# Peaks summed on TensorE, r_lo earlier, seven PSUM banks, adjacency loads released from the left scores

## The edit

The peaks of the first x chunk and of the weights go across partitions by a TensorE product with a matrix of ones (a sum in place of a maximum) instead of a GpSimd reduction; RDOWN is adapted. The weights load in two pieces. Zero products run before and between these sums. The r tiles turn over seven banks, the small weights come after tile 3, and r_lo of the first tiles stands ahead of the small split and of the last x_lo on VectorE; some small columns move to ScalarE or to a later place. GpSimd issues adjacency loads 4 and up behind the shift and no longer waits for sl_ready; it keeps one load more in flight.

```diff
...
 MAX = bass.bass_isa.ReduceOp.max
+ADD = bass.bass_isa.ReduceOp.add
 
...
 NC = len(CUT) - 1
+SMALL_AFTER = 3
 S6_AFTER = 8
-ROW_AFTER = 10
-WARM = 16
+COLS_AFTER = 5
+EXPO_AFTER = 7
+ROW_AFTER = 11
+WARM = 12
+BRIDGE = 5
 LEAD = 8
...
 XTOP = 2.0 ** 14
-RDOWN = 2.0 ** -21
+RDOWN = 2.0 ** -14
 TINY = 1e-30
...
         warm = sb("warm", [P, IB], F16)
+        ones = sb("ones", [P, P], F32)
         w_f = sb("w_f", [P, KT, 2 * D], F32)
...
         peaks_x = sb("peaks_x", [P, NC], F32)
-        peaks_w = sb("peaks_w", [P, 2], F32)
+        peaks_w = sb("peaks_w", [P, KT + 1], F32)
         top_x = sb("top_x", [P, NC + 1], F32)
...
         halfpow = sb("halfpow", [P, IT], F32)
-        u_f = sb("u_f", [P, JT, 2], F32)
         sl_wide = sb("sl_wide", [P, N], F32)
...
         v_loaded = sem("v_loaded")
-        w_loaded = sem("w_loaded")
+        w_loaded = [sem(f"w_loaded{k}") for k in range(KT)]
         misc_loaded = sem("misc_loaded")
...
         warm_set = sem("warm_set")
+        ones_set = sem("ones_set")
+        r_low_cols = sem("r_low_cols")
+        rscale_set = sem("rscale_set")
+        sums_kept = sem("sums_kept")
         rows_loaded = sem("rows_loaded")
...
         top_6_done = sem("top_6_done")
-        top_x_done = sem("top_x_done")
+        top_x_done = [sem(f"top_x_done{c}") for c in range(NC)]
         dve_step = sem("dve_step")
...
 
-        r_banks = [*att, *gcn[2:]]
+        r_banks = [att[0], att[1], gcn[0], gcn[2], gcn[3], att[2], att[3]]
+        sum_x, sum_w = gcn[2][:, 0:1], gcn[3][:, 0:1]
+        v_cols = gcn[1][:, 0:2 * KT]
+        sl_turn = gcn[1][0:JT, 0:P]
 
...
                 nc.gpsimd.partition_all_reduce(top_x[:, c:c + 1], peaks_x[:, c:c + 1], P,
-                                               MAXABS).then_inc(top_x_done, 1)
-
-            pool.wait_ge(peak_w_done, 1)
-            nc.gpsimd.partition_all_reduce(top_w[:, 0:1], peaks_w[:, 0:1], P, MAXABS).then_inc(top_w_done, 1)
-            top_of_x(0)
+                                               MAXABS).then_inc(top_x_done[c], 1)
+
             top_of_x(1)
...
             top_of_x(3)
+            load_adj(1)
             pool.wait_ge(peak_6_done, 1)
-            nc.gpsimd.partition_all_reduce(top_w[:, 1:2], peaks_w[:, 1:2], P, MAXABS).then_inc(top_6_done, 1)
-            load_adj(1)
+            nc.gpsimd.partition_all_reduce(top_w[:, 1:2], peaks_w[:, KT:KT + 1], P, ADD).then_inc(top_6_done, 1)
             load_adj(2)
...
             nc.gpsimd.partition_all_reduce(shift[:], nsr_top[:], P, MAX).then_inc(shift_done, 1)
-            landed(2)
-            pool.wait_ge(sl_ready[0], 16)
             for n in range(4, NB * NG):
                 load_adj(n)
-                landed(n - 1)
-            landed(NB * NG - 1)
+                landed(n - 2)
+            for n in range(NB * NG - 2, NB * NG):
+                landed(n)
             pool.wait_ge(misc_loaded, 16 * 3)
...
 
-            act.dma_start(w_f[:], w_rhs).then_inc(w_loaded, 16)
-            sum_of_x(0)
+            for k in range(KT):
+                act.dma_start(w_f[:, k, :], w_rhs[:, k, :]).then_inc(w_loaded[k], 16)
             act.wait_ge(scale_w_set, 1)
...
             act.wait_ge(v_done, 1)
-            nc.scalar.copy(w6[:, :, 4:6], gcn[0][:, 0:2 * KT].rearrange("p (k c) -> p k c", k=KT))\
-              .then_inc(v_copied, 1)
-            x_high(3)
+            nc.scalar.copy(w6[:, :, 4:6], v_cols.rearrange("p (k c) -> p k c", k=KT)).then_inc(v_copied, 1)
 
...
                 nc.scalar.activation(halves(r_hi, t), r_bank(t), ACT.Copy, scale=down(t)).then_inc(rh_done, 1)
-                if t == S6_AFTER + 2:
+                if t == 1:
+                    x_high(3)
+                if t == COLS_AFTER + 1:
+                    act.wait_ge(rscale_set, 1)
+                    act.wait_ge(s6_copied, NC)
+                    nc.scalar.activation(r_hi[:, :, G0 + D:G0 + D + 2], s6[:, :, 0:2], ACT.Copy,
+                                         scale=rscale[:]).then_inc(r_cols, 1)
+                if t == EXPO_AFTER + 1:
                     act.wait_ge(expo_set, 1)
...
                     act.wait_ge(sl_turned, 1)
-                    nc.scalar.copy(sl_rows[:], gcn[0][0:JT, 0:P]).then_inc(sl_in_rows, 1)
+                    nc.scalar.copy(sl_rows[:], sl_turn).then_inc(sl_in_rows, 1)
             act.wait_ge(sl_ready[0], 16)
...
 
+            nc.vector.memset(ones[:], 1.0).then_inc(ones_set, 1)
             nc.vector.memset(warm[:], 0.0).then_inc(warm_set, 1)
...
             def scale_of_x(c):
-                dve.wait_ge(top_x_done, c + 1)
-                scale_of(scale_x[:, c:c + 1], top_x[:, c:c + 1]).then_inc(scale_x_set[c], 1)
+                dve.wait_ge(top_x_done[c], 1)
+                scale_of(scale_x[:, c:c + 1], top_x[:, c:c + 1] if c else sum_x).then_inc(scale_x_set[c], 1)
+
+            def peak_of_w(k):
+                dve.wait_ge(w_loaded[k], 16)
+                nc.vector.tensor_reduce(peaks_w[:, k:k + 1], w_f[:, k, :], AX.X, ALU.max,
+                                        apply_absolute_value=True).then_inc(peak_w_done, 1)
 
...
 
-            dve.wait_ge(w_loaded, 16)
-            nc.vector.tensor_reduce(peaks_w[:, 0:1], w_f[:], AX.XY, ALU.max,
-                                    apply_absolute_value=True).then_inc(peak_w_done, 1)
+            peak_of_w(0)
+            peak_of_x(0)
+            peak_of_w(1)
             scale_of_x(0)
+            dve.wait_ge(top_w_done, 1)
+            scale_of(scale_w[:, 0:1], sum_w).then_inc(scale_w_set, 1)
             dve.wait_ge(scale_x_set[0], 1)
...
                                     ALU.mult).then_inc(xh_done[0], 1)
-            dve.wait_ge(top_w_done, 1)
-            scale_of(scale_w[:, 0:1], top_w[:, 0:1]).then_inc(scale_w_set, 1)
             w_low(0)
...
             peak_of_x(2)
+            nc.vector.tensor_copy(top_x[:, 0:1], sum_x)
+            nc.vector.tensor_copy(top_w[:, 0:1], sum_w).then_inc(sums_kept, 1)
+            dve.wait_ge(sums_kept, 1)
             x_low(1)
             scale_of_x(2)
-            x_low(2)
             scale_of_x(3)
...
                                     ALU.mult).then_inc(r_down_set, 1)
-            x_low(3)
-            dve.wait_ge(v_loaded, 16 * 3)
-            dve.wait_ge(v_copied, 1)
-            nc.vector.tensor_reduce(peaks_w[:, 1:2], w6[:], AX.XY, ALU.max,
-                                    apply_absolute_value=True).then_inc(peak_6_done, 1)
-            dve.wait_ge(top_6_done, 1)
-            link(scale_of(scale_w[:, 1:2], top_w[:, 1:2]))
-            link(nc.vector.tensor_scalar(w6_hi, w6[:], scale_w[:, 1:2], None, ALU.mult))
-            nc.vector.scalar_tensor_tensor(out=w6_lo, in0=w6[:], scalar=scale_w[:, 1:2], in1=w6_hi,
-                                           op0=ALU.mult, op1=ALU.subtract).then_inc(w6_split, 1)
-            nc.vector.tensor_scalar(unscale[:], top_x[:, NC:NC + 1], top_w[:, 0:1], UNSCALE, ALU.mult, ALU.mult)
-            nc.vector.tensor_scalar(unscale_z[:], top_x[:, NC:NC + 1], top_w[:, 1:2], UNSCALE, ALU.mult, ALU.mult)
-            nc.vector.tensor_scalar(unscale6[:], top_x[:, 0:NC], top_w[:, 1:2], 1.0 / (XTOP * XTOP), ALU.mult,
-                                    ALU.mult)
-            link(nc.vector.tensor_scalar(rscale[:], scale_x[:, NC:NC + 1], scale_w[:, 1:2], RDOWN, ALU.mult, ALU.mult))
+            x_low(2)
+
+            def small_peak():
+                dve.wait_ge(v_loaded, 16 * 3)
+                dve.wait_ge(v_copied, 1)
+                nc.vector.tensor_reduce(peaks_w[:, KT:KT + 1], w6[:], AX.XY, ALU.max,
+                                        apply_absolute_value=True).then_inc(peak_6_done, 1)
+
+            def small_split():
+                dve.wait_ge(top_6_done, 1)
+                link(scale_of(scale_w[:, 1:2], top_w[:, 1:2]))
+                link(nc.vector.tensor_scalar(w6_hi, w6[:], scale_w[:, 1:2], None, ALU.mult))
+                nc.vector.scalar_tensor_tensor(out=w6_lo, in0=w6[:], scalar=scale_w[:, 1:2], in1=w6_hi,
+                                               op0=ALU.mult, op1=ALU.subtract).then_inc(w6_split, 1)
+                nc.vector.tensor_scalar(rscale[:], scale_x[:, NC:NC + 1], scale_w[:, 1:2], RDOWN, ALU.mult,
+                                        ALU.mult).then_inc(rscale_set, 1)
+                link(nc.vector.tensor_scalar(unscale6[:], top_x[:, 0:NC], top_w[:, 1:2], 1.0 / (XTOP * XTOP),
+                                             ALU.mult, ALU.mult))
 
...
                 nc.vector.tensor_reduce(nsr_top[:], nsr[:], AX.X, ALU.max).then_inc(nsr_top_done, 1)
-                link(nc.vector.tensor_scalar(u_f[:], s6[:, :, 0:2], rscale[:], None, ALU.mult))
-                link(nc.vector.tensor_copy(r_hi[:, :, G0 + D:G0 + D + 2], u_f[:]))
-                nc.vector.tensor_tensor(r_lo[:, :, G0 + D:G0 + D + 2], u_f[:], r_hi[:, :, G0 + D:G0 + D + 2],
-                                        ALU.subtract).then_inc(r_cols, 1)
-                dve.wait_ge(misc_loaded, 16 * 3)
```

(63 more changed lines are left out.)

## The computation

```python
def layer(x, adj, W_sa, a_sa, W_gcnb, b_gcnb, Wa, ba, Wb, bb):   # x 2048x256, adj 2048x2048 of 0 and 1
    type_sum = adj @ x
    attn_a = sigmoid(concatenate([type_sum, x], axis=1) @ Wa.T + ba)
    attn_b = sigmoid(concatenate([type_sum, x], axis=1) @ Wb.T + bb)
    h = x @ W_sa
    scores = (h @ a_sa[0, :256])[:, None] + (h @ a_sa[0, 256:])[None, :]
    e = where(adj != 0, exp(-leaky_relu(scores, 0.01)), 0.0)
    x_a = (e / (sum(e, axis=1, keepdims=True) + 1e-05)) @ h
    x_b = adj @ (x @ W_gcnb) + b_gcnb
    return sigmoid(attn_a * x_a + attn_b * x_b)
out = layernorm(x + layer(x, adj, ...))
```

## Where the time went without the edit

| | |
|---|---|
| time, median of 3 | 192.81 us (191.83 to 194.65) |
| profiled execution, its own time | 192.92 us |
| its span | 190.9 us |
| TensorE (PE) busy | 174.0 us, 91% |
| VectorE (DVE) busy | 144.6 us, 76% |
| ScalarE (ACT) busy | 119.4 us, 63% |
| GpSimd (POOL) busy | 19.9 us, 10% |
| chain that ended last | PE 79%, DVE 7%, ACT 4%, issue 4%, DMA 3% |

### Profiler output for the unedited kernel

How to read it: one execution, slowest core, us unless ns; L and a number is a source line. 1 busy time by engine, 2 the same in 40 slices (tenths; PEclk the granted TensorE clock), 3 DMA queues, 4 the chain that set the end, 5 groups by cost and what they waited for, 6 DMA issues and landing times.

```text
span 190.9 us, 4046 instructions
## 1 busy us (share of the span) xinstructions
PE 174.0 (91%) x1465; PEld 139.0 (73%) x1465; DVE 144.6 (76%) x306; ACT 119.4 (63%) x206; POOL 19.9 (10%) x34
## 2 busy tenths in 40 slices
PE   7439849999999999999999999999999999999960
PEld 2115315448888888788888888888888888888850
DVE  0267786968999557097997877889968497999783
ACT  2146634359994474676954979497295949908331
POOL 0014030002122122000004000000400000040121
PEclk9958978999999999999999999999999999999995
DMA  5935069038999999884000200000020000002011
GB/s 163 391 93 91 19 107 217 10 109 208 181 169 185 173 198 161 167 278 165 0 5 0 110 0 0 0 0 0 0 110 3 0 0 3 2 0 88 27 55 55
DMA packets 5646, 16.92 MB, mean 89 GB/s; under 512 B 1264, under 2 KB 2048, under 8 KB 5504
## 3 DMA queue, kind: packets, MB, share of 16 engines
q0 software_dynamic: 2304, 8.39, 24.9%
q1 hardware_dynamic: 3184, 7.82, 11.5%
q10 hardware_dynamic: 144, 0.52, 0.9%
HBM read 23.01 MB, written 2.11 MB: 132 GB/s over the span
## 4 chain that ended last, share of the span: by engine, by line
PE 79%; DVE 7%; ACT 4%; issue 4%; DMA 3%; POOL 1%; POOLq 0%; DVEq 0%
PE gcn L871 14%; PE gcn L873 14%; PE att L881 14%; PE att L883 14%; PE att L887 14%; PE att L812 6%; DMA w_f<-in_w 3%; ACT r_hi L387 2%; PE gcn L812 1%; DVE x_parts L513 1%; ACT x_parts L361 1%; ACT w_hi L373 1%; DVE peaks_w L541 1%; POOL top_x L304 1%; ACT x_parts L366 1%
## 5 line engine op out<-in xcount | busy, mean ns | idle before, releaser
L881 PE MATMUL att<-r_hi,f_hi 128*128 128x257 f16 x256 | 61.5, 273 | 0.0
L883 PE MATMUL att<-r_lo,f_hi 128*128 128x256 f16 x256 | 61.4, 272 | 0.0
L871 PE MATMUL gcn<-r_hi,adj 128*128 128x258 f16 x256 | 60.0, 273 | 0.3 <-ACT x_parts L403 0.3
L873 PE MATMUL gcn<-r_lo,adj 128*128 128x258 f16 x256 | 59.8, 272 | 0.0
L487 DVE SCALAR_TENSOR_TENSOR f<-f,cap,adj 128x512 f32<-128x512 f32 x64 | 45.2, 746 | 17.6 <-ACT f L342 17.2
L887 PE MATMUL att<-r_hi,f_lo 128*128 128x257 f16 x256 | 44.4, 273 | 0.0
L496 DVE TENSOR_TENSOR f_lo<-f,f_hi 128x1024 f16<-128x1024 f32 x32 | 39.0, 1220 | 5.0 <-ACT f_hi L349 4.3
L342 ACT ACTIVATE f<-sl_wide,expo_b 128x512 f32<-128x512 f32 (+1 forms) x64 | 42.4, 713 | 0.0
L349 ACT CAST f_hi<-f 128x1024 f16<-128x1024 f32 x32 | 33.1, 1035 | 11.1 <-PE att L887 6.8
L871 PEld LDWEIGHTS gcn<-r_hi,adj 128*128 128x128 f16 (+1 forms) x256 | 24.9, 97 | 4.0 <-issue 0.6
L887 PEld LDWEIGHTS att<-r_hi,f_lo 128*128 128x128 f16 x256 | 24.9, 97 | 3.5 <-DVE f_lo L496 0.3
(11 more groups left out here) (107 smaller groups left out, 136.8 us busy)
## 6 DMA issues: line engine op xcount, KB each, us to landing
adj<-in_adjT POOLq DMA_DIRECT2D x16, 512.0 KB, 5.3
x_r<-in_xrows SPq DMA_DIRECT2D x1, 2048.0 KB, 7.7
out_dram<-x_r SPq DMA_DIRECT2D x3, 512.0 KB, 2.7
x_t<-in_xT SPq DMA_DIRECT2D x2, 512.0 KB, 6.7
sl_wide<-sl_dram SPq DMA_DIRECT2D x1, 768.0 KB, 5.1
x_t<-in_xT SPq DMA_DIRECT2D x1, 640.0 KB, 8.2
w_f<-in_w ACTq DMA_DIRECT2D x1, 512.0 KB, 5.2
out_dram<-x_r SPq DMA_DIRECT2D x4, 128.0 KB, 1.8
```

What stands on the lines that cost most here:

```text
L871: nc.tensor.matmul(gcn[it][:, 0:GC], a, r_hi[:, jt, G0:RC], start=(jt == 0), stop=False, skip_group_check=True)
L873: return nc.tensor.matmul(gcn[it][:, 0:GC], a, r_lo[:, jt, G0:RC], start=False, stop=(jt == JT - 1), skip_group_check=True)
L881: nc.tensor.matmul(att[it][:, 0:HC], f, r_hi[:, jt, 0:HC], start=(jt == 0), stop=False, skip_group_check=True)
L883: nc.tensor.matmul(att[it][:, 0:D], f, r_lo[:, jt, 0:D], start=False, stop=False, skip_group_check=True)
```

## Forecast, written ahead of the run

The prediction took a chain through all engines to bound the kernel ahead of the main loop, TensorE behind it. An opening gain of 6.3 us less a 0.8 us wait gave 5.5 us off 192.8: 187.3 us, range 184.4 to 190.4.

## Measured

The kernel now needs 0.8% more time.

| | before | after |
|---|---|---|
| time, median of 20 | 193.01 us (191.21 to 194.72) | 194.20 us (192.65 to 195.86) |
| ratio, 95% interval | | 1.008 [1.005, 1.0109] |
| span of the profiled execution | 190.9 us | 191.9 us |
| TensorE busy | 174.0 us | 175.7 us |

The change makes the kernel 0.8% slower. The ratio leaves out the few executions that fell into a slower state, so it differs a little from that of the medians. The forecast was 187.3 us, with a range of 184.4 to 190.4.

The account below looks back on a forecast made before the run.

Parts of the forecast that it names:

- the new wait of TensorE: Left scores' trip before the main loop: released adjacency loads share its DMA engines, making TensorE wait 0.8 us.
- strongest way to slower: Before the main loop: adjacency traffic triples the trip, by 10.7 us; TensorE idles, restarts at half clock; about 196 us.
- the band within 2%: Whole kernel: the outcome that its time changes by no more than 2% either way, given a chance of 0.28.
- 6.3 us: Opening stage: the net gain ahead of the main loop, which would then start near 36.7 us.
- 3 for the peaks: Opening: products with ones replace two GpSimd reductions, so the first r product starts at about 9.5 instead of 12.55 us.
- 3.55 for a bank stall: Products of r = xW: TensorE idles 3.55 us for a bank whose r_lo comes late; seven banks and earlier r_lo remove it.
- 1.7 for the clock: First r products: they start at a granted clock of 0.50; filling zeros until the data come saves perhaps 1.7 us.
- 2 given back: Behind the first three tiles: GpSimd's late first start falls on the second x chunk's peak; TensorE waits about 2 us.
- The prediction's three losses: Opening, up to the end of r = xW: the weights' peak 3 us, the bank stall 3.55 us, the clock 1.7 us.

## Afterwards

### Why the prediction was wrong

**Main cause.** The changed kernel took 194.20 us because the released adjacency loads stretched the left scores' trip through DRAM, from the end of the row copy to the first exponential, from 5.35 to 13.2 us. TensorE ran out of work for 6.57 us and then restarted at the lower of its two clock levels (granted clock 0.50). With only the wait of the loads put back, the kernel took 185.18 us, ratio 0.9616 [0.9571, 0.9661]. The release alone, put into the kernel before, took that from 192.9 to 201.09 us.

**The step that failed.** The prediction saw that the released loads would share the DMA engines with the trip, and took 0.8 us as the new wait of TensorE. It was 6.6 us, and the restart behind it cost 2.4 us more: with zero products filling the wait the time fell from 194.20 to 191.82 us. Together that is 9.0 us against 0.8, and it ate more than the 7.8 us that the opening gained. The mechanism stood in the prediction, as its strongest way to slower: trip tripled, half clock after the wait, 196 us. It came about, at two and a half times the trip. It had no chance of its own: 196 us is 1.6% above the old time and so lies in the band within 2%, which had 0.28, while the stated range ended at 190.4. What sized the 0.8 us was no row: the trip had only been seen on DMA engines that were idle before it (share 0.01 from 35 to 40 us; 8 KB stored in 1.4 us, 256 KB loaded in 3.6 us, against 4.4 and 8.7 us after).

**How much longer the trip could have been.** In the kernel before, the first pair of exponentials was ready in float16 at 47.16 us and TensorE's first attention product started at 49.94 us, straight behind its leading adjacency products: 2.8 us of slack. The faster opening moved the end of those products forward by 8.1 us (to 41.81) but the row copy by 6.7 us only, which left 1.4 us. A trip 7.9 us longer then means a wait of about 6.5 us, and 6.57 us were measured. With the trip at its old length (5.1 us, the wait of the loads put back) there was no wait.

**The gain of the opening was forecast too low.** The prediction had 6.3 us: 3 for the peaks, 3.55 for a bank stall, 1.7 for the clock, less 2 given back. In the profile the adjacency products started 8.3 us earlier: 2.4 from the earlier first product, 3.55 from the stall, 2.3 from all else behind the first product, and nothing given back. With the collision out of the way the kernel gained 7.8 us (193.0 to 185.2). The profiled execution of that kernel started its adjacency products 6.9 us earlier (36.00 us) and took 6.8 us less (186.12 against 192.92), so what the opening gains reaches the end. The prediction's three losses, each tested in the changed kernel with the wait of the loads put back (185.18 us), to a microsecond at best:
- The peaks on GpSimd again instead of TensorE: 186.77 us. The first r product had been put at 9.5 us; it came at 10.15 us in the changed kernel.
- The bank stall of 3.55 us was gone with early r_lo and seven banks together. Late r_lo with seven banks took 186.84 us with a stall of 1.73 us; early r_lo with six banks took 186.54 us with a stall of 0.48 us. So r_lo's earlier place does the larger part; what the stall would cost with both undone at once, no run here shows.
- The clock, whose 1.7 us no row had priced: the granted clock from 10 to 16 us rose from 0.50 to 0.78, but it lay anywhere from 0.63 to 0.79 in other profiled executions of the same opening, and without the five zeros ahead of the data the kernel took 185.37 us at 0.72: no gain of the zeros shows. What raised the clock there was not separated.

**The 2 us given back did not exist.** GpSimd's first reduction runs late, 2.35 us behind its request in the kernel before. The prediction moved that lateness onto the peak of the second x chunk and charged 2 us of TensorE's time for it. In the changed kernel that reduction ran 0.13 us after it was asked for (peak at 11.56 us, reduction at 11.69 us), and TensorE waited for nothing behind its first three tiles:

```profile
11.69 0.86 POOL L316 PARTITION_ALL_REDUCE top_x<-peaks_x  x1 [11.24 <-ACT x_parts L374]
```

In these runs GpSimd's first reduction is late by the time since the start, not by a fixed delay behind the first request: it ran at 9.59 us when asked at 7.2 us (the kernel before), at 8.84 us when asked at 7.1 us, and at 9.72 us when asked at 0.8 us. By 11.6 us that time had passed. GpSimd stood at that reduction from within the first microsecond in all of them, so a time counted from there looks the same; what fills it, the profile does not show. The Trainium skill, in "GPSIMD Engine Reference", section 2.1 Instruction dispatch, says that the first call of a freshly loaded kernel pays about 6 us that no instruction in the profile shows; the trace agrees that such a time exists (8.9 us of it after the earliest request), but not that it is a fixed 6 us behind the request, since the one asked for at 11.56 us paid 0.13 us.

**Why sharing hurt that much.** The trip is slow by the number of loads beside it: with up to three in flight it took 12.9 to 13.75 us in four kernels, with one 6.0 to 7.0 us in three, with none issued during it 5.0 to 5.35 us in seven. The DMA engines' share during the trip was 1.01 to 1.05 in the kernels with three, and 0.62 to 0.67 in those with one. The Trainium skill, in "DMA: Bandwidth & Descriptors", section Issuing engines are not separate DMA queues, says that transfers started by different engines run on the same 16 DMA engines and interleave. The trace agrees as to the sharing (8.7 us for the 256 KB beside loads, 3.6 us without). How the DMA engines order the packets of the two queues, and whether the number of loads or the traffic that they make is what counts, no run here shows.

**What the release could have been.** With two loads sent singly during the trip and three in flight afterwards, nothing waiting for the left scores, the kernel took 185.37 us. With the collision left alone and 16 leading adjacency tiles in place of 8, it took 185.17 us. Both equal the wait put back; none beats it, and TensorE then has hardly a gap left for earlier adjacency tiles to fill (with the wait put back it is busy for 139.63 of the 140 us from 36 us on).

### What to carry to other kernels

A wait that holds back bulk loads may protect a short transfer whose latency sits on the path: before removing it, look for the small round trip that runs just then, and price it from a stretch where the DMA engines are full, not idle. When one engine's start moves forward, check each of its suppliers against the new time; here one supplier moved back while its consumer moved forward. If a transfer must collide, limit the loads in flight during it or give the waiting engine independent work, and look for what else hangs on the end of the load loop.

### What the runs showed that had not been expected

- Two small transfers of 8 and 256 KB went from 1.4 and 3.6 us to 4.4 and 8.7 us beside up to three loads of 512 KB in flight; beside one at a time they took 1.7 to 2.8 and 3.5 to 4.6 us.
- Outside the trip the loads were issued about every 2.45 us with up to three in flight, and every 5.6 us with one. That slower pace made the kernel 206.13 us, by work of the first block that stood behind the load loop in program order: the x rows (19.3 us of waiting), and, with those moved forward to 56.8 us, GpSimd's reciprocal root (19.0 us, about 7 us of them behind the last load's landing and unexplained; 205.35 us in all).
- A first GpSimd reduction ran at 8.8 to 9.7 us after the start, even when it was asked for at 0.8 us.
